# GpSimd pauses at each split of the score maxima, and the low parts of wv and wo are made at another place

**Profiler page.** How to read it: one execution, slowest core, us unless ns; L and a number is a source line. 1 busy time by engine, 2 the same in 40 slices (tenths; PEclk the granted TensorE clock), 3 DMA queues, 4 the chain that set the end, 5 groups by cost and what they waited for, 6 DMA issues and landing times.

```text
span 271.5 us, 4553 instructions; the slowest of 8 cores (266.0 to 271.5 us)
## 1 busy us (share of the span) xinstructions
PE 183.1 (67%) x1689; PEld 139.4 (51%) x1689; DVE 190.7 (70%) x424; ACT 129.1 (48%) x191; POOL 88.5 (33%) x90
## 2 busy tenths in 40 slices
PE   0000000334598894079888999889699999999994
PEld 0000000333396661034333463459599999999993
DVE  3999999999879999987998849441776441322331
ACT  5100199201438743035667768854245754445440
POOL 5000000000649999900000001103545264455441
PEclk9999999999999999557999999999799999999999
DMA  3999100000008054000000000002513205323101
GB/s 99 272 334 336 55 0 0 2 2 5 1 29 319 4 198 153 0 2 2 4 3 4 2 4 0 0 5 58 178 60 116 60 4 174 114 66 114 59 0 58
DMA packets 8181, 19.65 MB, mean 72 GB/s; under 512 B 1152, under 2 KB 4960, under 8 KB 7776
## 3 DMA queue, kind: packets, MB, share of 16 engines
q1 hardware_dynamic: 7648, 18.81, 20.5%
q10 hardware_dynamic: 512, 0.56, 0.9%
HBM read 13.72 MB, written 0.84 MB: 54 GB/s over the span
## 4 chain that ended last, share of the span: by engine, by line
PE 47%; DVE 14%; DMA 3%; ACT 3%; issue 3%; POOL 2%; DVEq 0%; ACTq 0%
PE ring L1052 8%; PE ring L996 6%; PE ring L997 5%; PE ring L998 5%; PE av_ps L1069 5%; DVE m_split L884 5%; PE side L996 3%; PE side L997 3%; PE side L998 3%; DVE m_neg L876 2%; ACT probs L715 2%; DMA gates<-gate_dram 2%; PE av_ps L997 2%; PE av_ps L998 2%; PE av_ps L996 2%
## 5 line engine op out<-in xcount | busy, mean ns | idle before, releaser
L945 POOL TENSOR_TENSOR act_l<-gated,act_h 128x384 fp32r<-128x384 f32 x36 | 36.9, 1028 | 55.5 <-ACT act_h L668 55.3
L764 DVE TENSOR_TENSOR gated<-gated,gates 128x384 f32<-128x384 f32 x32 | 19.7, 618 | 40.9 <-ACT gated L657 35.3
L876 DVE TENSOR_REDUCE m_neg<-ring 128x2 f32<-128x768 f32 x48 | 44.2, 951 | 5.5 <-PE ring L1052 4.6
L497 PE MATMUL kps<-ZR,GR 128*32 128x32 f32 x256 | 7.3, 242 | 57.6 <-DVE mark L468 57.6
L715 ACT ACTIVATE probs<-ring 128x768 f32<-128x768 f32 x48 | 37.9, 809 | 16.9 <-PE ring L1052 13.3
L1052 PE MATMUL ring<-QK 64*128 64x384 f32 x192 | 34.8, 424 | 4.1 <-ACT probs L715 3.0
L497 PEld LDWEIGHTS kps<-ZR,GR 128*32 128x32 f32 x256 | 6.8, 155 | 58.0 <-issue 47.9
L996 PE MATMUL ring<-dn_h,act_h 128*128 128x256 f32 x108 | 31.1, 288 | 2.5 <-POOL act_l L945 2.5
L1052 PEld LDWEIGHTS ring<-QK 64*128 64x128 f32 x192 | 17.2, 195 | 29.0 <-issue 14.6
L668 ACT ACTIVATE act_h<-gated 128x384 fp32r<-128x384 f32 x36 | 18.8, 523 | 25.9 <-DVE gated L764 24.7
L997 PE MATMUL ring<-dn_l,act_h 128*128 128x256 f32 x108 | 30.8, 285 | 0.0
(11 more groups left out here) (209 smaller groups left out, 466.7 us busy)
## 6 DMA issues: line engine op xcount, KB each, us to landing
gates<-gate_dram SPq DMA_DIRECT2D x16, 384.0 KB, 3.6
up_raw<-in_w_up SPq DMA_DIRECT2D x1, 2304.0 KB, 17.9
dn_raw<-in_w_down SPq DMA_DIRECT2D x1, 2304.0 KB, 23.5
QK<-qk_h SPq DMA_DIRECT2D x8, 192.0 KB, 2.4
QK<-qk_h SPq DMA_DIRECT2D x4, 384.0 KB, 2.7
QK<-qk_l SPq DMA_DIRECT2D x8, 192.0 KB, 2.4
ws_raw<-in_w_small SPq DMA_DIRECT2D x1, 1040.0 KB, 11.3
out<-h SPq DMA_DIRECT2D x2, 384.0 KB, 2.5
```

Source lines behind the costliest of these rows:

```text
L497: ins = pe.matmul(to, left[:, c].rearrange("p a b -> p (a b)"), right[:, c].rearrange("p h w -> p (h w)"), start=left is GR, stop=left is GI)
L764: dve.tensor_tensor(gated[:, u % 3, :], gated[:, u % 3, :], gates[at % GATE_RING][:, q % 2, :], ALU.mult) \
L876: read(dve.tensor_reduce(m_neg[b][:, n // NT // PART, n % NT, :, n // NT % PART], psum(what, n, b).rearrange("p (e n) -> p e n", e=2)[:, : ...
L945: pool.tensor_tensor(act_l[:, u % 3, :], gated[:, u % 3, :], act_h[:, u % 3, :].bitcast(f32), ALU.subtract).then_inc(lo_done, 1)
```

**Timings so far.**

- Measured time, median of 2 runs: 276.09 us (272.61 and 279.56)
- Profiled execution, own time: 273.3 us
- Its span on the slowest core: 271.5 us (the cores: 266.0 to 271.5)
- Busy: TensorE, VectorE, ScalarE, GpSimd: 183.1, 190.7, 129.1, 88.5 us
- Chain that ended last, share of `DVE m_split L884`: 5%
- m_split by line 884, 8 casts of 128x12: 13.9 us in all

**Task.**

```python
h = jnp.concatenate([ssm_kernel(log_dt, A, B, C=x), txt], axis=1)
h = h + attention(layernorm(h))          # 16 heads of 16, softmax over 384 keys
h = h + ffn(layernorm(h))

# attention, cut
Q, K, V = proj(Wq, bq), proj(Wk, bk), proj(Wv, bv)
attn = softmax(Q @ K.T / scale * scale_matrix)
x = x + (attn @ V) @ Wo.T + bo
# ffn, cut: 2 shared experts, 16 routed experts gated by the top 4 of a softmax
shared = einsum(gelu(x @ shared_up), shared_down)
routed = einsum(gelu(x @ routed_up) * gate, routed_down)
```

**Modification.** A new step `rest` in GpSimd's list waits until the split of one part of the maxima is over (its low part written). Seven of them, for all parts but the last one of batch element 1, stand between the weight pieces, with at most three pieces between two of them. `wl0.0` stands before `ln10.1` instead of after it. The other engines' lists are the same.

```diff
--- before.py
+++ after.py
@@ -118,11 +118,11 @@
 """)
 
 POOL_STEPS = spelled("""
-    one0.0 ln10.0 one1.0 ln10.1 wl0.0 one0.1 one1.1 bo0.0 hb0.0 w9.0 w10.0 bo0.1 hb0.1 w11.0 w12.0 w13.0 w14.0 w15.0
-    w16.0 w17.0 w0.0 w1.0 w2.0 w3.0 w4.0 w5.0 w6.0 w7.0 w8.0 ln_mean0.0 ln_stats0.0 lo0.0 lo1.0 lo2.0 lo3.0
-    ln_mean0.1 lo4.0 lo5.0 lo6.0 ln_stats0.1 lo7.0 lo8.0 lo9.0 lo10.0 lo11.0 lo12.0 lo13.0 lo14.0 lo15.0 lo16.0
-    lo17.0 lo0.1 lo1.1 lo2.1 lo3.1 lo4.1 lo5.1 lo6.1 lo7.1 lo8.1 lo9.1 lo10.1 lo11.1 lo12.1 lo13.1 lo14.1 lo15.1
-    lo16.1 lo17.1
+    one0.0 ln10.0 one1.0 wl0.0 ln10.1 one0.1 one1.1 bo0.0 hb0.0 w9.0 w10.0 rest0.0 bo0.1 hb0.1 rest1.0 w11.0 w12.0
+    w13.0 rest2.0 w14.0 w15.0 w16.0 rest3.0 w17.0 w0.0 w1.0 rest0.1 w2.0 w3.0 w4.0 rest1.1 w5.0 w6.0 w7.0 rest2.1
+    w8.0 ln_mean0.0 ln_stats0.0 lo0.0 lo1.0 lo2.0 lo3.0 ln_mean0.1 lo4.0 lo5.0 lo6.0 ln_stats0.1 lo7.0 lo8.0 lo9.0
+    lo10.0 lo11.0 lo12.0 lo13.0 lo14.0 lo15.0 lo16.0 lo17.0 lo0.1 lo1.1 lo2.1 lo3.1 lo4.1 lo5.1 lo6.1 lo7.1 lo8.1
+    lo9.1 lo10.1 lo11.1 lo12.1 lo13.1 lo14.1 lo15.1 lo16.1 lo17.1
 """)
 
 SP_STEPS = spelled("""
@@ -959,6 +959,9 @@
                         pool.wait_ge(x_ready, 1)
                         low_part(pool, ws_flat, 2 * WMAT, 3 * WMAT).then_inc(small_split, 1)
                         low_part(pool, ws_flat, 3 * WMAT, WSMALL).then_inc(small_split, 1)
+                    elif what == "rest":
+
+                        pool.wait_ge(max_low, b * PARTS + n + 1)
                     elif what == "bo":
                         full(pool, "xT", KT - 1, b)
                         pool.tensor_tensor(xn[b][:, :, :], xn[b][:, :, :],
```

**After the run.** The kernel now needs 5.3% less time.

The changed kernel took 258.22 us (median of 11 runs, 257.88 to 273.61); the kernel before took 276.66 us (median of 10 runs, 271.54 to 282.42). The ratio is 0.9472, with a 95% interval of 0.9449 to 0.9495. The ratio leaves out, as slow runs, the five times of the kernel before from 279.56 us up and the 273.61 us of the changed kernel, so it compares with about 272.6 us (258.22 / 0.9472). The fifth experiment shows a cause in the kernel itself for times near 280 us; with them, the medians lie 18.4 us apart.

A forecast was written before the change was run, and what follows sets the result against it. The prediction took the kernel to be bound by no engine's throughput but by a stall on one tiny VectorE cast; 11.6 + 1 + 2 = 14.6 us off 272.6 to 273.3 us gives 258 us, range 254.5 to 262.

The forecast's parts named there:

- The cast is freed: Second split of the maxima: with GpSimd idle when it comes, its 11.78 us cast loses 11.6 us, fully on the chain.
- The slow clock behind the stall: From 116 to 130 us the granted clock is 0.67; at full clock about 2 us come off.
- The first split: Its two instructions, 1.11 and 0.77 us beside GpSimd, are freed by a pause: 1.5 us, of which 1 is counted.
- a fixed stall: At the second split, VectorE seems held off until GpSimd's queue of sixteen weight pieces runs dry; the cast takes 11.78 us.
- The cost of the pauses: In GpSimd's list: little, as three pieces (3.7 us) fit between the nearest splits (about 4.8 us); last pieces end near 145 us.
- The moved low parts of wv and wo: Put ahead of the second layernorm, they fill a gap in GpSimd and move nothing by more than half a microsecond.
- The strongest way to no gain: Time returns as waits at later splits or maxima (7 splits, 1 to 2 us each) or lower clock: near 270 us.

The follow-up runs named there:

- The fifth experiment: The kernel before, unchanged, run again with the spans of all cores read: 280.33 and 280.56 us.

**Why the prediction was right in its time, and wrong in its picture of the stall.**

The main cause of the outcome: GpSimd made sixteen weight pieces without a gap, and VectorE's split of the second part of the score maxima into a high and a low part, a cast of 12 numbers per partition, waited 11.78 us behind ten of them, with TensorE and ScalarE waiting for it. With GpSimd paused at the splits the cast takes 0.16 us. The pauses alone give the gain (259.23 us; 258.87 us on another chip, beside 259.59 us for the whole change), and a gap of 0.08 us after each piece, with no wait for a split, gives nearly all of it too (260.73 and 260.88 us, the two lowest of its four times).

**The time.** 258 us was forecast as 272.6 to 273.3 us less 14.6 us, and 258.22 us was measured. Term by term, between the slowest cores of the two profiled executions (spans 271.5 and 256.6 us, 14.9 apart):

- *The cast is freed, 11.6 us.* It went from 11.78 to 0.16 us, as forecast, and all of it lay on the path.
- *The slow clock behind the stall, 2 us.* From the second split to the start of the last one it is 53.45 us before (104.05 to 157.5) and 39.99 us after (104.11 to 144.10). Of these 13.5 us, 11.6 are the cast; the other 1.8 (13.46 - 11.62, rounded) go to the clock, which was 0.67 from 116 to 130 us and is 1.00 now. The size was right for this core. The eight cores of the execution before bear it out: the stretch took 51.97 us on core 1, where the clock was 0.88, and 53.66 us on core 4, where it was 0.65, with the same cast of 11.78 us on both; less that cast, the clock cost 0.4 to 2.1 us. The windows of these two cores (stretch, length, busy us of PE, PEld, DVE, ACT, POOL, clock, DMA):

```profile
116.00:130.00 14.00, 12.53 (x84) 5.06 (x81) 12.45 (x21) 7.63 (x11) 0.00 (x0) 0.88 0.01 3
...
116.00:130.00 14.00, 12.90 (x71) 5.51 (x74) 10.95 (x19) 7.05 (x10) 0.00 (x0) 0.65 0.01 3
```

- *The first split, 1 us.* Its two instructions took 1.11 and 0.77 us and take 0.16 and 0.17 us, and from the start of the first split to that of the second it is 11.30 us before and 10.32 us after: the 1 us came off. But it does not show in the total, as the slowest core after began its first split 1.04 us later (93.79, not 92.75). VectorE's scale and add of the second layernorm took 2.92 us there and 2.38 us on the slowest core before; on six of the eight cores after it took 1.26 or 1.27 us.
- *Not in the sum: 1.5 us from the last split to the end*, 114.0 us before (271.5 - 157.5) and 112.5 us after (256.6 - 144.1). PEclk of before has a slice at 7 there (the 29th, 190 to 197 us) and that of after none. With the pauses alone a profile had the same dip in the same slice, so it isn't tied to the stall. That this 1.5 us made up for the 1.04 us above is luck: 11.6 + 1.8 + 1.0 - 1.0 + 1.5 is 14.9.

**The step that failed: a fixed stall, at one place, in which VectorE is held off until GpSimd's queue runs dry, and with it the base that the gain was taken from.** The prediction read the one profiled execution and took a base of 272.6 to 273.3 us, though the other of the two times was 279.56. The stall it read was real and did end with the queue, but the runs show something nearer to a lottery on each core: a VectorE instruction is let in at the end of the GpSimd instruction that runs, or it is passed over, in all but one of the cases seen until GpSimd pauses. The kernel before can lose at its first split too: in a run of 280.33 us one core had the first cast at 22.40 us instead of 1.09, and ended at 278.1 us where the seven others ended by 270.3. That is a wait of 22 us, where the sum had 1 us for the first split. Eight cores draw and the slowest one counts, which fits that five of its ten times were 279.56 us or more. So the medians lie 18.4 us apart (276.66 and 258.22), of which the forecast explained 14.6. That 258 us still came out is because the base was a time without such a held first split, and the changed kernel has no held split on any core of its profiles: ten of its eleven times lie within 257.88 and 258.95 us. In the eleventh, 273.61 us, four cores had a granted clock of 0.86 to 0.94, and its splits were not traced.

The same lottery shows when only one pause is made, before the sixteen pieces: 268.44 us. There the first split, ahead of the pause, was held up to 3.00 us on two cores, until GpSimd came to the pause. The third split was let in within 1.3 us on all cores, though ten pieces or more were still to come, and the fourth waited 2.5 to 4.0 us, to the end of the row, on three cores. A queue that must run dry would have held the third one for about 15 us.

The page "SBUF — State Buffer" of the Trainium skill, section "Who interferes with whom", says that a cast can contend with GpSimd for a shared pair of ports, and that who comes first has the pair for one whole instruction. The trace agrees that the cast is blocked and not slowed (it ends 0.04 us after a GpSimd instruction, at 115.83), but one instruction is 1.25 us here, and the cast was blocked over ten to twenty of them; here the measurement decides.

**The cost of the pauses, "little".** Right: three pieces take 3.75 us and the closest two splits are 5.46 us apart. No split is touched, and the last piece ends at 138.05 us, where about 145 was forecast.

**The moved low parts of wv and wo, "not more than half a microsecond".** Alone they gave no gain (278.46 us beside 280.29 us). Among kernels with the pauses no difference could be told (259.59 us with the move, 258.87 us without). But moved without pauses they shift the row of pieces about 2.5 us forward, not half a microsecond, and who loses was another there: four cores were held 20 to 21 us at the first split, and the second split took 10.3 us on the others.

**The strongest way to no gain**, that the time comes back as waits at later splits or as a lower clock: did not happen with pauses at seven splits. With the one pause about 10 us of it did (268.44 us), partly as splits that wait and partly as a granted clock of 0.64 from 116 to 130 us on the slowest core.

**What to carry to other kernels.**

Where VectorE and GpSimd work at once, look for a tiny VectorE instruction whose maximum is far above its median (0.17 and 11.78 us for the same cast), and for a GpSimd row without gaps that ends just before it does. It need not be moved elsewhere: let GpSimd wait at the points where VectorE has a short step on the path, or break the row with a wait for its own instruction before (260.73 us at best here, where the pauses gave 258.22). Where times of a kernel fall into two groups, compare the same instruction on all cores, as the slowest core may be slow for a cause that the profiled one does not show.

**What the runs showed of the hardware that was not expected.**

- A VectorE instruction that meets back-to-back GpSimd instructions either gets in at the next end (casts of 0.4 to 1.3 us) or stays out over many (4.03, 11.78, 20.25 and 22.40 us). What decides is open, and the moment of arrival alone does not: the first cast got in when it came 0.78 us after the start of a GpSimd instruction of 1.86 us, and on one core when it came 1.37 us after it, but on others it came 1.19 and 1.32 us after it and was held, 3.00 and 22.40 us.
- 0.08 us of idle GpSimd between two instructions was enough to let VectorE in on every core (no cast over 1.24 us).
- VectorE's scale and add of the second layernorm, with two inputs in SBUF, took 2.38 us beside GpSimd's subtraction of weights and 1.26 us beside its memsets. The page "SBUF — State Buffer" of the Trainium skill, "Who interferes with whom", has it that a VectorE instruction with two SBUF inputs contends with GpSimd instructions that read and not with those that only write; this case agrees (1.26 and 2.38 us).
- After 12 us in which TensorE was busy 1.59 us its granted clock was 0.50, the level of 1.2 GHz, for the next 7 us and 0.83 on average for the 7 us behind them, 0.67 over the 14 us, though it was busy 12.65 us of them. On the slowest core this cost 1.8 us. With the clock at 1.00 after the change TensorE is busy 12.45 and VectorE 13.12 of these 14 us.
